# Eight-stage transformer program on one core: activations kept in place, key band by multiplication, joined mask and selector products

### What is the reference?

```python
# layer 0: attention over 256 tokens with relative positions clipped at 2, then a top-2 mixture of 4 experts
# layer 1: attention in a window of 64 around each token, then a top-2 mixture of 8 experts
# layer 2: attention of blocks of 64 to keys picked by a Hilbert order, then a butterfly feed-forward
# layer 3: attention to hashed key buckets (8 tables of 16 corners), then the ternary feed-forward:
h = silu(x @ w1.T * s1) * (x @ w2.T * s2)       # 128 -> 512
h = gelu(h @ h1.T * t1)                         # 512 -> 512
h = gelu(h @ h2.T * t2)                         # 512 -> 512
y = h @ w3.T * s3                               # 512 -> 128
x = layernorm(x + y)                            # after each attention and each feed-forward part
```

### What does the change do?

The buffers `xg`, `xr`, `xn`, `xnf` and all DMA between them and `x_tok` and `x_feat` are gone: products read `x_feat` in place, the norm writes `x_tok` in place, ScalarE copies the turned result to `x_feat`. Set-up loads the tokens in four pieces and waits only for the parameters of attention 0. In `flow_attention` the two query masks of a head are one product and so are its two selector products; in kind "band" the key masks are gone and the exponentials are multiplied by a band of ones and zeros in SBUF, even pairs of heads on GpSimd and odd pairs on VectorE; the first projection comes before the constants are ready. In the mixtures the first quarter of the weights is split before the ranking. In `lsh_attention` the first 12 units of corner logits alternate between two pairs of banks. The ternary stage is rewritten: no loop instruction, the next group's first layer between the two deep layers, and stores issued by SyncE.

```diff
-                sp.dma_start(core.x_tok[:], D["x"].rearrange("(t p) d -> p t d", p=P)).then_inc(x_in, 16)
+                for c in range(groups // 2):
+                    tiles = slice(2 * c * TILES, 2 * (c + 1) * TILES)
+                    sp.dma_start(core.x_tok[:, tiles, :], rows[:, tiles, :]).then_inc(x_in[c], 16)
...
-                sp.wait_ge(core.params_in, 16 * len(params))
+                sp.wait_ge(first_in, 16 * len(early))
```

Mixtures, VectorE:

```diff
                 split(0)
+                dve.wait_ge(core.ffn_in, core.wide_loads)
+                weight_lows(0)
                 dve.wait_ge(mask_made, 2)
                 compare(0)
                 rank_experts(0)
-                dve.wait_ge(core.ffn_in, core.wide_loads)
-                for c in range(4):
...
+                for c in range(1, 4):
+                    weight_lows(c)
```

`flow_attention` (GpSimd, TensorE, ScalarE, VectorE; `lsh_attention` has the same edit of `store` and `norm`):

```diff
+                    if not rel:
+                        pool.tensor_tensor(prob[:, at, :, 0:nk], prob[:, at, :, 0:nk], band[:].unsqueeze(1).to_broadcast([P, 2, nk]),
+                                           ALU.mult).then_inc(kept, 1)
+                        return
...
-                        masked(q_regions, places[2 * half:2 * half + 2])
+                        for _, b in places[2 * half:2 * half + 2]:
+                            pe.matmul(q_masked(b), core.identb[:], masks[:], start=True, stop=False, skip_group_check=True)
...
-                        masked(k_regions, places[2 * half:2 * half + 2])
...
-                        for i, (h, b) in enumerate(places):
-                            row = row_of(h)
-                            last = pe.matmul(bank[:, b, c:c + width], spread[row:row + 32, h % 4, :],
-                                             shift[row:row + 32, s, other:other + width],
-                                             start=False, stop=True, skip_group_check=True)
...
+                    for i, (h, b) in enumerate(places):
+                        row = row_of(h)
+                        last = pe.matmul(bank[:, b, 0:nk], spread[row:row + 32, h % 4, :], shift[row:row + 32, s, 0:nk],
+                                         start=False, stop=True, skip_group_check=True)
...
-                    act.copy(core.xnf[:, g % 2, :], bank[:, first_bank(("turn", g, 0)), :]).then_inc(frame.turned_out, 1)
-                    act.dma_start(core.x_tok[:, g * TILES:(g + 1) * TILES, :], core.xn[:, g % 2]).then_inc(x_stored[g % 2], 16)
-                    act.wait_ge(frame.turned_out, g + 1)
-                    act.dma_start(core.x_feat[:, g * GT:(g + 1) * GT], core.xnf[:, g % 2, :]).then_inc(x_stored[g % 2], 16)
+                    act.wait_ge(projected, g + 1)
+                    act.wait_ge(valued, min(g + 2, groups))
+                    act.copy(feat(g), bank[:, first_bank(("turn", g, 0)), :]).then_inc(turned_out, 1)
...
+                def keep_odd(n, pair):
+                    at = place_of(n, pair)
+                    dve.wait_ge(expd, 8 * n + pair + 1)
+                    dve.tensor_tensor(prob[:, at, :, 0:nk], prob[:, at, :, 0:nk], band[:].unsqueeze(1).to_broadcast([P, 2, nk]),
+                                      ALU.mult).then_inc(kept_odd, 1)
...
+                    if not rel and keys_behind(n, step):
+                        seq, quad = keys_behind(n, step)
+                        keep_odd(seq, 2 * quad + 1)
```

`lsh_attention`:

```diff
+    FILL = 12
+    unit_bank = lambda unit: 2 if unit < FILL and unit % 2 else U_BANK
...
-                    if unit:
+                    if unit >= FILL:
                         pe.wait_ge(lowered, unit)
+                    elif unit >= 2:
+                        pe.wait_ge(lowered, unit - 1)
```

Ternary stage, TensorE's order:

```diff
-                for_groups(pe, core.groups, body)
-                down(core.groups // 2 - 1, 1)
+                up(0)
...
+                for g in range(groups):
+                    deep_layer(g, 0)
+                    if g:
+                        down(g - 1)
+                    if g + 1 < groups:
+                        up(g + 1)
...
+                    deep_layer(g, 1)
+                down(groups - 1)
```

More of the change, by code:

```diff
@@ L68, in _ @@
                 pass
[L71 to L109, removed]
@@ L112 @@
[L112 to L220, removed]
@@ L226, in setup @@
     with ExitStack() as ctx:
-        x_in = core.sem(ctx, "x_in")
+        x_in = [core.sem(ctx, f"x_in{c}") for c in range(groups // 2)]
+        first_in = core.sem(ctx, "first_in")
         ident_in = core.sem(ctx, "ident_in")
@@ L232, in setup @@
         half = core.sem(ctx, "setup_half")
+        early = [p for p in params if p[1].startswith("l0_")]
+        late = [p for p in params if not p[1].startswith("l0_")]
+        core.params_count = 16 * len(late)
         with nc.Block() as block:
@@ L800, in key_heads @@
                         pool.wait_ge(k_made, 8 * (2 * g - 2))
-                    for a in range(4):
+                    for a in (0, 2, 1, 3):
                         if rel:
@@ L971, in key_scores @@
                     c = 0
-                    for r, (tile, other, width, _, mask) in enumerate(k_regions):
+                    for r, (tile, other, width) in enumerate(k_regions):
                         for h, b in places:
@@ L995, in weigh @@
                     c = 0
-                    for r, (kt, q0, queries, _, _) in enumerate(k_regions):
+                    for r, (kt, q0, queries) in enumerate(k_regions):
                         for i, h in enumerate(QUADS[quad]):
@@ L1033, in turn @@
                     b = first_bank(("turn", g, 0))
-                    pe.wait_ge(frame.norm_done, g + 1)
+                    pe.wait_ge(norm_done, g + 1)
                     vacated(("turn", g, 0))
                     for t in range(TILES):
-                        last = pe.transpose(bank[:, b, t * P:(t + 1) * P], core.xn[:, g % 2, t, :], core.ident[:])
-                    last.then_inc(frame.turned, 1)
+                        last = pe.transpose(bank[:, b, t * P:(t + 1) * P], core.x_tok[:, g * TILES + t, :], core.ident[:])
+                    last.then_inc(turned, 1)
+                pe.wait_ge(weights_made, 1)
+                project(0)
+                pe.wait_ge(pre, 1)
+                pe.matmul(bank[:, MISC, 0:(NV + 1) * P], core.ones_row[:], rows[:].rearrange("p a b -> p (a b)"),
+                          start=True, stop=True).then_inc(pre_pe, 1)
+                pe.wait_ge(pre, 2)
+                pe.wait_ge(pre_mask, MASKS)
                 for n, step in sections:
@@ L1084, in shift_copy @@
                         act.wait_ge(k_made, 8 * (n - 1))
-                    act.copy(shift[:, n % 2, :], bank[:, MISC, 0:SEQ]).then_inc(shift_out, 1)
+                    c = 0
+                    for _, other, width in k_regions:
+                        last = act.copy(shift[:, n % 2, c:c + width], bank[:, MISC, other:other + width])
+                        c += width
+                    last.then_inc(shift_out, 1)
                 def near_exps(n):
@@ L1141, in _ @@
                         near_exps(n - 1)
-                for u in range(2):
-                    act.wait_ge(x_stored[u], 32 * (groups // 2))
             @block.vector
@@ L1207, in maxima @@
                     c = 0
-                    for qt, _, keys, _, _ in q_regions:
+                    for qt, _, keys in q_regions:
                         last = dve.tensor_reduce(smax[:, s, qt, h:h + 5:4], bank[:, b:b + 2, c:c + keys], AX_X, ALU.max)
@@ L1487, in _ @@
                 pe.wait_ge(pre, 2)
-                pe.matmul(bank[:, O_BANK, :], mneg[:, 0].rearrange("p j h -> p (j h)"), wkp[:], start=True, stop=True)
                 def vacated(entry, b):
@@ L1966, in ternary_ffn, with _, norm_root @@
         out_scale = sb("out_scale", [P, P])
+        acc = sb("acc", [P, TILES, P])
+        feat = lambda g: core.x_feat[:, g * GT:(g + 1) * GT]
+        tokens = lambda g: core.x_tok[:, g * TILES:(g + 1) * TILES, :]
+        nth = lambda g, layer, o: (g * 2 + layer) * F + o
         with nc.Block() as block:
+            @block.gpsimd
+            def _(pool):
+                def norm_root(g):
+                    pool.wait_ge(norm_stats, g + 1)
+                    if g:
+                        pool.wait_ge(norm_done, g)
+                    pool.tensor_tensor(core.var_eps[:], core.meanvar[:, :, 1], core.eps[:], ALU.add).then_inc(norm_eps, 1)
+                    pool.wait_ge(norm_eps, g + 1)
+                    pool.tensor_tensor(core.rstd[:], core.var_eps[:], core.minus_half[:], ALU.pow).then_inc(norm_rstd, 1)
+                for g in range(groups):
+                    norm_root(g)
             @block.sync
             def _(sp):
-                for_groups(sp, core.groups, lambda it, u: frame.load(sp, it, u, up_done, 2 * F))
-            @block.gpsimd
-            def _(pool):
-                frame.pool(pool)
+                for g in range(groups):
+                    sp.wait_ge(norm_done, g + 1)
```

(162 more changed lines are left out.)

436 lines of the change are left out of this document (161 added, 275 removed).

### What does the profiler show before the change?

The page is one execution under the profiler, slowest core; times in us unless marked ns, Lnnn a source line. Parts: engine busy times, 40 slices in busy tenths (PEclk is TensorE's granted clock), DMA queues, the critical chain, the costliest instruction groups (busy, mean ns, idle before and its releaser), DMA issues. The chain is left out here.

```text
span 2497.2 us, 50402 instructions
## 1 busy us (share of the span) xinstructions
PE 2093.1 (84%) x20550; PEld 1659.9 (66%) x20550; DVE 1431.1 (57%) x3461; ACT 817.1 (33%) x1312; POOL 730.0 (29%) x939
## 2 busy tenths in 40 slices
PE   3888888699995999987999979887887877588887
PEld 2566656588884677766888857565665665367666
DVE  3655564455553445546777747457899997333333
ACT  0333333322221333332222212232344443344343
POOL 1434444201111222215565623223444443000000
PEclk7988888899997999997999978795798998699999
DMA  4000000000002000001100010000000000100000
GB/s 133 6 19 19 19 23 23 18 1 1 1 1 72 6 19 36 23 23 68 35 18 35 18 47 1 1 18 5 6 6 23 31 14 18 43 1 26 21 17 21
DMA packets 29994, 56.98 MB, mean 23 GB/s; under 512 B 4800, under 2 KB 10443, under 8 KB 28750
## 3 DMA queue, kind: packets, MB, share of 16 engines
q1 hardware_dynamic: 18638, 39.19, 4.5%
q10 hardware_dynamic: 11136, 14.68, 1.6%
HBM read 22.41 MB, written 2.10 MB: 10 GB/s over the span
## 5 line engine op out<-in xcount | busy, mean ns | idle before, releaser
L1209 DVE TENSOR_REDUCE a_smax<-bank 128x2 f32<-128x320 f32 (+2 forms) x512 | 232.2, 516 | 220.1 <-PE bank L946 220.0
L560 DVE TENSOR_TENSOR m_hid<-m_silu,bank 128x512 f32<-128x512 f32 x256 | 175.6, 687 | 220.3 <-PE bank L393 162.7
L459 ACT ACTIVATE m_silu<-bank 128x512 f32<-128x512 f32 x256 | 153.1, 598 | 444.9 <-PE bank L393 444.9
L402 PEld LDWEIGHTS bank<-wide,m_hid 128*128 128x128 f32 x2048 | 266.2, 191 | 20.9 <-DVE m_hid L560 2.9
L402 PE MATMUL bank<-wide,m_hid 128*128 128x128 f32 x2048 | 271.8, 276 | 2.0 <-DVE m_hid L560 2.0
L1098 ACT ACTIVATE a_prob<-bank 128x768 f32<-128x768 f32 (+1 forms) x256 | 179.8, 754 | 269.1 <-PE bank L981 269.0
L391 PE MATMUL bank<-m_x_hi,m_w_hi 128*128 128x512 f32 x512 | 223.7, 437 | 8.7 <-DVE m_w_lo L551 8.7
L392 PE MATMUL bank<-m_x_lo,m_w_hi 128*128 128x512 f32 x512 | 202.4, 395 | 0.0
L393 PE MATMUL bank<-m_x_hi,m_w_lo 128*128 128x512 f32 x512 | 201.7, 394 | 0.0
L1448 POOL TENSOR_TENSOR a_corner<-a_corner,a_csum 128x1024 f32<-128x1024 f32 x64 | 123.6, 1932 | 249.0 <-DVE a_csum L1861 249.0
L975 PE MATMUL bank<-a_qf,a_kz 32*128 32x160 f32 (+2 forms) x2048 | 134.3, 352 | 33.3 <-DVE a_smax L1209 25.9
(11 more groups left out here) (400 smaller groups left out, 4448.7 us busy)
## 6 DMA issues: line engine op xcount, KB each, us to landing
xg<-x_feat SPq DMA_DIRECT2D x32, 256.0 KB, 2.4
xr<-x_tok SPq DMA_DIRECT2D x32, 256.0 KB, 2.3
wide<-in_m_w SPq DMA_DIRECT2D x6, 1024.0 KB, 6.9
x_tok<-xn ACTq DMA_DIRECT2D x24, 256.0 KB, 2.3
x_feat<-xnf ACTq DMA_DIRECT2D x24, 256.0 KB, 2.4
fold_wst<-in_f_up SPq DMA_DIRECT2D x9, 512.0 KB, 3.9
fold_wst<-in_f_down SPq DMA_DIRECT2D x9, 512.0 KB, 4.8
wide<-in_f_h SPq DMA_DIRECT2D x2, 1024.0 KB, 8.2
```

The costliest lines, as they stand in the source:

```text
L402: last = pe.matmul(bank[:, DOWN + nth % 2, t * P:(t + 1) * P], hid[:, k % 2, t * P:(t + 1) * P], w2[:, f, :], start=(f % FT == 0 and t == ...
L459: act.activation(silu[:, k % 2, :], bank[:, UP1 + k % 2, :], ACT.Silu).then_inc(silu_done, 1)
L560: dve.tensor_tensor(hid[:, k % 2, :], silu[:, k % 2, :], bank[:, UP3 + k % 2, :], ALU.mult).then_inc(hid_done, 1)
L1209: last = dve.tensor_reduce(smax[:, s, qt, h:h + 5:4], bank[:, b:b + 2, c:c + keys], AX_X, ALU.max)
```

### How fast was the old version?

| | |
|---|---|
| time, median of 3 runs | 2494.13 us (2493.63 to 2498.78) |
| profiled execution, its own time | 2498.91 us |
| its span | 2497.2 us |
| TensorE busy, granted clock | 2093.1 us, 0.902 |

### Did it help?

| | before | after |
|---|---|---|
| time, median | 2496.45 us (4 runs, 2493.63 to 2501.89) | 2374.96 us (4 runs, 2374.72 to 2386.82) |
| span of the profiled execution | 2497.2 us | 2373.0 us |
| TensorE busy, granted clock | 2093.1 us, 0.902 | 2021.7 us, 0.919 |

What follows compares the result with a forecast made beforehand. It took TensorE as the bound of the second attention's steady part and VectorE of the third's. Gains inside stages and at borders add: 44 + 28 + 42 + 38 = 152, so 2342 us; predicted 2340 us, range 2285 to 2400.

Steps and rivals of the forecast that it cites:

- Attention 1: Second streamed attention, steady part: TensorE sets the pace; removed mask products bring a group to 33.5 us, 44 us in the stage.
- The multiplies: Key band of attention 1 as multiplies: 13 us on GpSimd and 7 on VectorE per group, VectorE near 27.5.
- way to slower: Both attentions: multiplies hinder each other and the maxima, TensorE starves, clock falls to 0.75, end near 2505 us; slower 0.03.
- Attention 0: First attention: two mask products per head, about 182 ns each, become one; 3.5 us per group, 28 us.
- Ternary stage: Last stage: the next group's first layer fills waits between layers, 23.3 us idle in four groups; 5.3 per group, 42 us.
- Borders: Stage borders: DMA copies, their landing and stores vanish, set-up loads in pieces, constants overlap; 38 us with the third attention's fill.
- this start: Start of the second attention, 56 us holding 34.05 of TensorE at 0.75 clock: a gain of 6 us.

### Why the forecast of 2340 us held only within its range

**The main cause of the measured 121.5 us is the ternary stage**, 56.8 us of it. With the next group's first layer put back ahead of the deep layers, the kernel took 2401.0 us and the stage 20.7 us more. With, besides, each deep layer waiting for its whole input, it took 2426.9 us and the stage 52.3 us more than after, 316.0 us of the 320.5 before. So order and waits part by part are most of it. The copies, loop instructions and stores hold the last 4.5 us and perhaps 10 more: the run with both edits lacked 1.6 us per group of the waits of the kernel before and had in their place 1.3 us more of TensorE's work, at a clock of 0.95 and not 1.00 (an estimate from one group of each trace, times eight).

**The forecast was four terms, 44 + 28 + 42 + 38 = 152 us.** The traces gave 6.4 + 14.4 + 51.6 + 51.6 = 124 us, where the inside of attention 0 and 1 runs from the first maxima to the last copy of a turned result, and that of the ternary stage from its first product of the first layer; the rest are borders. The end of 2375 us lies inside 2285 to 2400 us, but two terms were too large by 51 us together and two too small by 23, so that the end came as near as it did is in part luck.

**Attention 1 (forecast 44 us inside the stage, measured 6.4): the step that failed.** The forecast took TensorE, busy 151.67 of 158.00 us, for the bound: near 30 us of work and 3.5 us of waits, a group of 33.5 us, from 39 (the rows have 39.5). Both parts were too small. TensorE's work shrank from 37.9 to 32.4 us per group at clock 1.00: the key masks took 5.3 us with them and not 6.7, and joining the query masks and selectors saved 0.2 us and not 2. The waits were 6.3 us, and the group only went from 39.5 to 38.7. Under the busy engine lay a second bound of nearly its length: three pairs of PSUM banks go round, so a key product waits until the maxima of the query scores have left a pair, the next query product until the exponentials have, and the masks had filled those waits. TensorE's wait for the maxima rose from 0.3 to 3.7 us per group. Without the multiplies and without key masks the group took 37.8 us, with the masks back on TensorE 39.4 us. With the maxima over half the keys an early group took 34.1 us in place of 36.1 at the same clock, while taking the multiplies away left it at 36.1. In later groups VectorE's norm, 2.25 us for four tiles, came ahead of the shortened maxima, TensorE waited 2.4 us and its clock fell, and that gain was lost. The Trainium skill, "Perfetto Trace Analysis", section Matmuls, says that independent groups of products should rotate through PSUM banks so that the evacuation of one overlaps the products of the next. By that rule the trace agrees in part: with three pairs the overlap covered the waits, but only while there was mask work to cover them with.

**The multiplies (forecast 13 us on GpSimd and 7 on VectorE per group, near the bound).** Their prices were right, 1551 and 820 ns, and VectorE came to 27.6 us per group as forecast, but their weight was not that of a bound: they cost 0.9 us per group, and nothing in a group without a norm. The norm took 1.2 us longer beside them (last section), which may be all of their cost. The forecast's way to slower, TensorE starving behind them with a clock near 0.75, did not happen; the clock stayed at 1.00. Its end of 2505 us does not follow from its terms either: with both attentions and the borders lost and 42 us of the ternary stage kept, 2494 becomes 2452 us.

**Attention 0 (forecast 28 us, measured 14.4 inside the stage).** The forecast of 3.5 us per group came true in the group that it was read from, 51.3 to 47.9 us, but not by its mechanism. It priced a mask product at 182 ns, the busy time of the products of one width divided by their number; the two widths take turns and overlap, and all 64 together were busy 6.8 us, 106 ns each. One product per head takes 6.3 us, so joining the masks saved 0.5 us. The selector products went from 6.8 to 3.9 us, and the clock stood at 0.93 in place of 0.87; the two were not taken apart. That the sum came to 3.4 is luck. It was multiplied by eight groups, but the first three, in which the pipeline fills, take 110.7 us where they took 108.8: the number of groups like the one that was read was mis-sized too.

**Ternary stage (forecast 42 us, measured 51.6 beside its start).** The idle time was right, 23.3 us in four groups, and so was that it goes; the group went from 37.5 to 30.8 us, 6.7 in place of 5.3. The forecast gave it all to the order. The waits part by part, which the new kernel has too, did about half: with the order put back alone the group took 34.1 us, with both put back 37.3. What they are worth with the new order in place was not run.

**Borders (forecast 38 us, measured 51.6): set-up 2.8, attention 0 12.7, attention 1 14.9, attention 3 16.0, start of the ternary stage 5.2.** The first maxima of attention 1 came 12.1 us after the stage's first instruction in place of 24.3. Before, the first products waited for a copy. Its rows in the timeline (start, length, what, and in brackets the idle time before):

```profile
780.56 0.50 SPq L753 DMA_DIRECT2D xg<-x_feat  x1
...
791.08 2.05 PE L900 MATMUL bank<-xg,a_wqs 128*128 128x512 f32 x2 [7.63 <-DMA xg<-x_feat]
...
804.88 1.29 DVE L1209 TENSOR_REDUCE a_smax<-bank 128x2 f32<-128x320 f32 x3 [9.15 <-PE bank L946]
```

and the DMA issues of those 22 us (KB each, median us to landing):

```profile
wide<-in_m_w SPq DMA_DIRECT2D x3, 1024.0 KB, 6.8
...
xg<-x_feat SPq DMA_DIRECT2D x2, 256.0 KB, 10.4
```

The copy of 256 KB had been issued behind three loads of 1 MB for the next mixture and landed after 10.4 us, where the median of all 32 such copies was 2.4 us. In the kernel after, the product reads in place, 0.4 us after the first instruction:

```profile
750.75 2.07 PE L740 MATMUL bank<-x_pad,a_wqs 128*128 128x512 f32 x2 [3.49 <-DVE a_bqs L991]
...
762.53 1.69 DVE L1047 TENSOR_REDUCE a_smax<-bank 128x2 f32<-128x320 f32 x4 [5.85 <-PE bank L779]
```

The forecast had 6 us for this start. In attention 3 the second pair of banks gave about 3 to 6 of the 16 us, by the kernel with one pair. Splitting the first quarter of the weights before the ranking let the first product of mixture 0 start 2.8 us after its stage's beginning in place of 6.1, and the stage stayed at 317.7 against 318.0 us.

### What carries over to other kernels?

Before counting a removed product of a busy engine as time, ask what would be waited for without it: trace one step of the buffer ring (product, evacuation, next product in the same banks) and compare its length with the engine's busy time; here TensorE was busy 37.9 of 39.5 us per group, and 5.5 us less work was worth 0.8 us. Count the time of a product from all products of its line together, not from one shape among several that take turns. When an operation has been made shorter and nothing is gained, look for one long wait and for what stands ahead of the operation on its own engine, as the norm did here. When a layer waits for all of its input before its first product, waiting part by part can be worth as much as a new order of the work. A copy inside the chip at a stage's start can land late when a large load was issued just before it, so look at the landing of that one copy and not at the median.

### What did the runs show of the hardware?

- VectorE's norm of one tile, which reads one SBUF tile and writes SBUF, took 645 ns in attention 1 while GpSimd multiplied, and 342 ns in the run without the multiplies. The two rows, of one group each, the kernel after and the run without key masks:

```profile
L1118 DVE TENSOR_SCALAR x_tok<-acc,meanvar,rstd 128x128 f32<-128x128 f32 x4 | 2.3, 645 | 0.3 <-POOL rstd L690 0.3
```

```profile
L1112 DVE TENSOR_SCALAR x_tok<-acc,meanvar,rstd 128x128 f32<-128x128 f32 x4 | 1.1, 342 | 0.0
```

  The Trainium skill, "GPSIMD Engine Reference", section Specifications, says that GpSimd shares its SBUF interfaces with VectorE and contends with VectorE's two-port modes and its operations of two SBUF inputs. By that rule the trace agrees as far as it goes: the norm, with one SBUF tile as its input, would have to be in a two-port mode, and no run here shows its mode. The maxima, which read PSUM, kept 484 ns in both runs.
- With the maxima over half the keys, TensorE's granted clock fell from 1.00 to 0.50 once per group, three times in a row, each time at the end of a wait of 2.4 us or soon after; 0.96 was the mean of the group. In the kernel after, whose longest wait in such a group is 1.3 us, the clock stayed at 1.00, although TensorE was busy a smaller share of its early group (85% against 90%). So here the fall went with one long wait; no edit tested it.
- On GpSimd, the key heads of attention 1 (one multiply of 128x512) took 1562 ns, those of attention 0 (an addition and a multiply of the same tile) 767 ns, in both kernels.
